# A two-block transformer forward pass on eight cores: queries of pair 1 by shared rounds, five PSUM banks for the first rounds, three loads behind the second maxima

## The chip, the cores and the metric

The kernel runs on all eight cores of one Trainium2 chip. Cores 2b and 2b+1 share batch row b: each computes the whole first block for its row and half of the query tiles of the second. The time is the device time in microseconds of the slowest core.

## The reference

x has 4 rows of 1024 tokens with 128 features. Four sublayers follow each other, each `x = layernorm(x + f(x))`:

```python
# 1: grouped attention, 8 heads, 2 latent key/value heads of width 32
q = (x @ wq).reshape(Bq, Tq, N_KV, N_REP, HEAD_DIM)
k = einsum('bkhl,ld->bkhd', (x @ wk_down)..., wk_up)
v = einsum('bkhl,ld->bkhd', (x @ wv_down)..., wv_up)
y = softmax(causal(q . k * scale)) . v ;  out = y @ wo
# 2: int8-quantized linear layer: rows of x and columns of rhs scaled to +-127, rounded, multiplied
# 3: causal attention with rotary embedding, 16 heads of width 8
# 4: gelu MLP with ternary weights
scale = maximum(mean(abs(w)), 1e-08);  w_t = clip(round(w / scale), -1, 1)
out = gelu(x @ w_t1.T + b1) @ w_t2.T + b2
```

## The kernel before

**Units of work.** The 1024 tokens are four pairs of 256 (`PAIRS`, c = 0 to 3). Sublayer 1 has eight groups, (pair, g) with g the key/value head; sublayer 3 has one group for each pair. For every group three kinds of steps run:

- `max`: TensorE multiplies a block of 128 queries with the keys up to it (L792), and VectorE reduces each row to its maximum (L1235 for blocks with the causal diagonal, L1238 for others). When all of a group's maxima are there, `split` (L1152) negates them and splits them in two parts, the round `X` (L675) transposes them, ScalarE copies them to `mrow`, and SP's queue moves them by two DMAs into two spare rows of `queries` (L612).
- `exp`: TensorE computes transposed scores with the maxima already subtracted through these rows (L808), ScalarE takes the exponent (L840), GpSimd masks diagonal blocks (L949).
- `values`: TensorE multiplies by the values into one accumulator bank (L748 to L756).

Everything else on TensorE is a *round*: a few matmuls into one PSUM bank of `ps_pt`, emptied by ScalarE, VectorE or both, after which the bank is free for a later round. There are two such banks (`PT_RING = 2`), used in turn; a round waits until the round two before it has been emptied (L766 to L769). Two further banks hold `exp` (`ps_st`), three `max` (`ps_s`), one `values` (`ps_acc`).

**Rounds of the opening.** `WQ g` (L636) folds the query weights of head group g with the key up-projection. `K (g, h)` (L640) makes the keys for half h of the tokens. `QD (g, c, jp)` (L648) makes the queries of two heads for pair c in place: ScalarE writes the high part straight into `queries` (L861), VectorE subtracts to get the low part (L1076). This direct way serves pairs 0 and 1 (`DIRECT = 2`). `Q g` (L643) makes the queries of all four heads for pairs 2 and 3 in one matmul of 512 columns into `QH` and `QL` (L857, L1070), and SP then moves them into `queries` by 12 DMAs for each g (L599), three for each head. `V` and `WVO` make the values and the folded output weights.

**Loads.** SP issues packA and xT in halves, then waits for packA's first half and issues packB (which holds w1 and w2, the MLP's weights), xr, rope and b2 (L581 to L589). After that its queue serves the moves in the order `ORDER["sp"]`.

**Order.** The order of every engine is made at build time by a list scheduler (`engine_orders`, L270). Steps form chains; each has stages on engines with assumed costs (`COST`, `CHAIN`, `LANDS`). Whenever an engine is free, the step with the highest urgency among those able to run is appended. Urgency is the longest path to the end plus hand-set weights: `BONUS` by kind, `EARLY` by step, `HOLDS` for the later stages of a round. `KEEP_WARM` puts a number of dummy matmuls (L772) ahead of a named round on TensorE, and `WARM_UP` a number ahead of everything (L762). Sublayers 2 to 4 and the norms are rounds and parts in the same scheme; the ternary weights are made on GpSimd (L1008 to L1015) after ScalarE has taken their absolute means (`abs`, L895) and a round `SUM` has added them up.

```python
            sp.wait_ge(in_A0, 16)
            sp.dma_start(packB[:, :], packB_d).then_inc(in_B, 16)
            sp.dma_start(xr[:, :, :], ...).then_inc(in_xr, 16)
            sp.dma_start(rope[:, :, :, :], rope_d).then_inc(in_rope, 16)
            sp.dma_start(b2[:, :], ...).then_inc(in_b2, 16)
            for _, name, arg in ORDER["sp"]:
```

Of the kernel before, what the change touches and what calls it, by code (L numbers as in the profile page):

```python
# [29 lines left out]
P = 128  # L30
# [3 lines left out]
PAIR = 2 * P  # L34
# [95 lines left out]
DIRECT = 2  # L130
# [15 lines left out]
def mlp_slots(first):  # L146
# [6 lines left out]
CHAIN = {"exp": 600, "values": 500, "max": 700}  # L153
LANDS = {"WQ": 4900, "K": 5000, "V": 8000, "WVO": 19500, "rhs": 19500, "abs": 19500, "QD": 5000, "Q": 5000}
DMA_TIME, DMA_ISSUE = 1800, 600
WARM_UP = 12
# [21 lines left out]
def stages(step):  # L178
# [21 lines left out]
    if a[0] == "Q":  # L200
        return COST["K"]
# [10 lines left out]
def needs_of(step):  # L212
# [39 lines left out]
    if name == "gelu":  # L252
# [3 lines left out]
        "Q": lambda: [r("WQ", arg)], "QD": lambda: [r("WQ", arg[0])], "RHS": lambda: [p("rhs")], "SUM": lambda: [p("abs")], "ternary": lambda: [r("SUM")],  # L256
# [4 lines left out]
        "KS": lambda: [r("XT", arg)] + ([p("rot", arg - 1)] if arg else []), "QS": lambda: [r("XT", arg)], "V1": lambda: [r("XT", arg)],  # L261
# [8 lines left out]
def engine_orders():  # L270
# [6 lines left out]
              rounds(("K", (0, 1)), ("Q", 0), ("K", (1, 1)), ("Q", 1)), rounds(("V", 0)), rounds(("WVO", 0))]  # L277
# [54 lines left out]
    def first_stage(k):  # L332
# [7 lines left out]
        if step[0] == "round" and len(banks) >= PT_RING:  # L340
            if banks[-PT_RING] not in held:
                return None
            start = max(start, held[banks[-PT_RING]] + HANDOFF)
        return step, start

    while any(h < len(x) for h, x in zip(heads, chains)) or waiting:
# [34 lines left out]
        else:  # L381
# [6 lines left out]
    "X": 200000, "F": 60000, "ternary": 5000, "XT": 5000, "Z": -100000, "split": 60000, "WVO": 10000, "abs": 5000, "V1": 5000,  # L388
    "norm1": -20000, "KS": 20000, "A": 60000, "FF": 5000, "norm2": -5000, "Y": 9000, "V": 5000, "norm4": 200000, "norm3": 0, "lo": 200000,
    "heads": -5000, "SUM": -5000, "gelu": 10000, "QX": 60000, "A1": 0, "XT3": 0, "own": -10000, "rot": 60000, "take": 20000, "Q": -8000,  # L390
    "hi": 0,
}
EARLY = {
    "gelu 0": 20000, "norm4 1": -1000, "exp 10": -300,
}
HOLDS = 20000
# [12 lines left out]
          ("w1", FF), ("w2", FF), ("b1", FK), ("flag", 2), ("heads", HU))  # L409
# [3 lines left out]
def two_blocks(nc, xT_d, xr_d, packA_d, packB_d, rope_d, b2_d, qrows_d, krows_d, out_d):  # L413
    ctx = ExitStack()
    with ctx:
# [28 lines left out]
        for pack, tile in ((PACK_A, packA), (PACK_B, packB)):  # L444
# [71 lines left out]
        in_A0, in_A1, in_x0, in_x1, in_xr, in_B, in_rope, in_b2, in_rows, in_rows2 = (sem(f"in_{n}") for n in (  # L516
            "A0", "A1", "x0", "x1", "xr", "B", "rope", "b2", "rows", "rows2"))
# [49 lines left out]
        def bank(name, arg):  # L567
            return ps_pt[ROUND[name, arg] % PT_RING]
# [748 lines left out]
```

## Time and profile before

| | |
|---|---|
| median of 3 runs | 237.79 us (237.31 to 240.54) |
| the profiled execution | 239.51 us |
| its span (slowest core, core 0) | 237.6 us |
| spans of the eight cores | 231.0 to 237.6 us |
| busy on core 0 | TensorE 92%, VectorE 71%, weight loads 54%, ScalarE 52%, GpSimd 33% |
| moved by DMA on core 0 | 11.59 MB, 49 GB/s over the span |

The profile is of one execution, read on its slowest core unless a core is named. Busy shares are means over stages with different limits, so the stretches matter more than the sums. The granted clock is TensorE's, as a share of its full 2.4 GHz; it has two levels, 1.2 and 2.4 GHz, and a mean between them says how long each held. "[idle before <-X]" is how long the engine stood idle before the row, and what ended that.

### The profile page before, as it was taken

Reading aid. Unit: us, or ns where it says so; the run is one execution under the profiler, and the core shown is the slowest. Engines: PE = TensorE matmul, PEld = TensorE weight load, DVE = VectorE, ACT = ScalarE, POOL = GpSimd, SP = SyncE. Lnnn points to the kernel's source line nnn. Section 1 sums busy time; section 2 is a strip of 40 time slices with the busy share of each in tenths; the row PEclk is TensorE's granted clock in tenths of the full one; section 3 lists DMA queues with packets and bytes.
Section 4 is the critical chain, followed back from the end, with each engine's and each line's share of the span. In section 5 each row is a group of like instructions: output and inputs, shape, how many; then the busy total and the mean of one; then the engine's idle time right before and its main releaser. Section 6 shows DMA issues by size and latency. Waiting matters only on the chain.

```text
span 237.6 us, 4823 instructions; the slowest of 8 cores (231.0 to 237.6 us)
## 1 busy us (share of the span) xinstructions
PE 218.6 (92%) x1543; PEld 128.6 (54%) x1544; DVE 168.6 (71%) x571; ACT 124.0 (52%) x242; POOL 77.4 (33%) x132
## 2 busy tenths in 40 slices
PE   7886999999599799999999999999799999997982
PEld 3554665455255554574464447667456665553741
DVE  0689598989959889798869869998449876012321
ACT  2234545536144374255536536765575787788320
POOL 8300201499603652314243214244621110032131
PEclk9999799999769999999999999999999999999799
DMA  6996013420000002220232223000123100000000
GB/s 158 265 138 204 3 45 78 100 50 3 1 0 3 12 1 72 62 69 1 73 81 53 51 63 78 15 3 0 25 69 81 34 5 1 3 3 0 11 22 14
DMA packets 9784, 11.59 MB, mean 49 GB/s; under 512 B 2450, under 2 KB 7442, under 8 KB 9490
## 3 DMA queue, kind: packets, MB, share of 16 engines
q1 hardware_dynamic: 9664, 11.06, 19.1%
q0 software_dynamic: 96, 0.23, 0.6%
q8 instruction: 13, 0.21, 0.4%
q14 instruction: 11, 0.09, 0.1%
HBM read 4.59 MB, written 0.26 MB: 20 GB/s over the span
## 4 chain that ended last, share of the span: by engine, by line
PE 71%; POOL 8%; DVE 7%; DMA 4%; issue 4%; ACT 4%; SPq 1%; POOLq 0%; DVEq 0%; ACTq 0%
PE ps_st L808 15%; PE ps_s L792 15%; PE ps_acc L756 10%; PE ps_acc L748 9%; DMA queries<-mrow 4%; PE ps_pt L679 2%; PE ps_pt L642 2%; PE ps_st L762 2%; PE ps_pt L736 2%; DVE scratch L1235 1%; POOL tern L1008 1%; POOL tern L1010 1%; PE ps_pt L705 1%; PE ps_pt L709 1%; POOL probs L949 1%
## 5 line engine op out<-in xcount | busy, mean ns | idle before, releaser
L840 ACT ACTIVATE probs<-ps_st 128x512 f32<-128x512 f32 x152 | 85.2, 596 | 52.5 <-PE ps_st L808 51.9
L1235 DVE CUSTOM_DVE_ANT_0 scratch<-ps_s,causal 128x256 bf16<-128x256 f32 (+3 forms) x128 | 63.5, 518 | 8.1 <-PE ps_s L792 6.6
L949 POOL TENSOR_SCALAR_AFFINE_SELECT probs<-probs 128x512 f32<-128x512 f32 (+1 forms) x40 | 21.7, 544 | 93.9 <-ACT probs L840 93.3
L1238 DVE TENSOR_REDUCE mx<-ps_s 128x1 f32<-128x512 f32 x64 | 43.9, 686 | 10.7 <-PE ps_s L792 10.1
L756 PE MATMUL ps_acc<-probs,V 128*64 128x512 f32 x128 | 35.4, 632 | 2.6 <-POOL probs L949 2.6
L792 PE MATMUL ps_s<-KT,queries 96*128 96x512 f32 (+2 forms) x96 | 34.8, 427 | 1.1 <-issue 0.6
L808 PE MATMUL ps_st<-queries,KF 102*128 102x512 f32 x80 | 33.2, 445 | 1.6 <-ACT probs L840 1.5
L792 PE MATMUL ps_s<-KF,queries 100*128 100x512 f32 (+1 forms) x96 | 32.5, 396 | 0.1
L808 PE MATMUL ps_st<-queries,KT 98*128 98x512 f32 x72 | 28.0, 434 | 3.7 <-DMA queries<-mrow 3.5
L748 PE MATMUL ps_acc<-probs,V 128*9 128x128 f32 x640 | 25.6, 279 | 0.0
L792 PEld LDWEIGHTS ps_s<-KT,queries 96*128 96x128 f32 x96 | 17.3, 198 | 14.8 <-DVE mx L1235 6.8
L792 PEld LDWEIGHTS ps_s<-KF,queries 100*128 100x128 f32 x96 | 16.7, 190 | 9.6 <-DVE mx L1235 4.8
L808 PEld LDWEIGHTS ps_st<-queries,KF 102*128 102x128 f32 x80 | 14.7, 190 | 9.5 <-ACT probs L840 6.6
L748 PEld LDWEIGHTS ps_acc<-probs,V 128*9 128x9 f32 x640 | 13.7, 91 | 11.3 <-issue 8.4
L808 PEld LDWEIGHTS ps_st<-queries,KT 98*128 98x128 f32 x72 | 13.4, 197 | 10.1 <-ACT probs L840 5.9
L847 ACT ACTIVATE OT<-ps_acc 128x512 f32<-128x512 f32 x12 | 7.2, 598 | 16.0 <-PE ps_acc L753 12.3
L973 POOL TENSOR_SCALAR var<-mv 128x2 f32<-128x2 f32 (+1 forms) x16 | 3.6, 225 | 35.6 <-DVE mv L1042 35.5
L756 PEld LDWEIGHTS ps_acc<-probs,V 128*64 128x64 f32 x128 | 6.5, 137 | 11.7 <-issue 10.5
L999 POOL TENSOR_TENSOR QHLm<-QHL,packB 128x512 fp32r<-128x512 f32 x8 | 8.3, 1042 | 8.3 <-DVE QHL L1196 5.2
L1148 DVE TENSOR_TENSOR tern<-ps_pt,tern 128x128 f32<-128x128 f32 x4 | 1.2, 292 | 13.5 <-PE ps_pt L736 13.5
L1235 DVE DVE_READ_ACCUMULATOR2_ANT mx<- 128x1 f32 x128 | 10.6, 83 | 0.1
L974 POOL TENSOR_TENSOR rstd<-var,minus_half 128x2 f32<-128x2 f32 (+1 forms) x16 | 10.2, 639 | 1.3
(149 smaller groups left out, 281.3 us busy)
## 6 DMA issues: line engine op xcount, KB each, us to landing
queries<-QHLm SPq DMA_DIRECT2D x48, 64.0 KB, 2.0
queries<-QHL SPq DMA_DIRECT2D x24, 64.0 KB, 2.0
KF<-QHL SPq DMA_DIRECT2D x48, 32.0 KB, 1.9
packB<-packB_in SPq DMA_DIRECT2D x1, 1477.0 KB, 12.5
rope<-rope_in SPq DMA_DIRECT2D x1, 1024.0 KB, 17.8
xT<-xT_in SPq DMA_DIRECT2D x2, 256.0 KB, 5.4
xr<-xr_in SPq DMA_DIRECT2D x1, 512.0 KB, 15.7
packA<-packA_in SPq DMA_DIRECT2D x1, 368.0 KB, 3.5
```

The source lines that it names most:

```text
L642: last = pe.matmul(pt[0:SPLIT_ROWS, :], parts["wk3"][:, col(g, SPLIT_ROWS)], xT[:, col(h, 512)], start=True, stop=True)
L748: last = pe.matmul(acc[BLOCK * j:BLOCK * j + HD1 + 1, P * u:P * u + P], V1[:, i, HU * u + j, :], pr[:, P * j:P * j + P], start=(u == 0 and ...
L756: last = pe.matmul(acc[64 * u:64 * u + 64, :], V0[:, i, g, :], pr, start=(i == 0), stop=False, skip_group_check=True, tile_position=(0, 64 ...
L792: pe.matmul(ps_s[m % S_RING][:, 0:wide], q, k, start=True, stop=True).then_inc(s_full, 1)
L808: pe.matmul(out[:, :], k, q, start=True, stop=True).then_inc(st_full, 1)
L840: act.activation(probs[:, e % PROBS_RING, :], ps_st[e % ST_RING][:, :], ACT.Exp, scale=SCALE[GROUPS[E_STEPS[e][0]][0]]).then_inc(st_free, 1)
L847: act.activation(OT[:, G % 2, :], ps_acc[G % ACC_RING][:, :], ACT.Copy).then_inc(acc_free, 1)
L949: return pool.affine_select(out=view, in_=view, compare_op=ALU.is_ge, fill=0.0, base=0, pattern=[[0, heads], [1, P]], channel_multiplier=-1)
L974: pool.tensor_tensor(rstd[:, k, 0:tiles], var[:, k, 0:tiles], minus_half[:, 0:tiles], ALU.pow).then_inc(rstd_ready, 1)
L999: then(pool.tensor_tensor(dst[:, :, :], src[:, s % 2, PAIR:].unsqueeze(1).to_broadcast([P, HU, P]), keep, ALU.mult))
L1235: dve.tensor_tensor_reduce(out=scratch[:, m % 2, 0:w], in0=src, in1=(causal0, causal1)[l][:, 512 - w:512], scale=1.0, scalar=LOWEST, op0=A ...
L1238: dve.reduce_max(dst, src, axis=AX.X).then_inc(s_free, 1)
```

## The change

- `DIRECT` is 1: `QD` rounds make the queries of pair 0 only. `Q` becomes `Q (g, h)` in two parts, h = 0 of 256 columns (pair 1) and h = 1 of 512 (pairs 2 and 3), each with its own eviction; a move now waits for both parts and carries three pairs, not two.
- The first 12 rounds rotate over five banks: the two of `ps_pt`, the accumulator and the two of `ps_st`. The first `values` and the first two `exp` wait until those rounds have been emptied.
- The part of packB with w1 and w2 (moved to its end), rope and b2 are issued on SP's queue after the DMAs of the second group's maxima (`LATE_LOADS = (1, 1)`). `abs` waits for the new semaphore `in_W`.
- `WARM_UP` goes from 12 to 8; `KEEP_WARM` places 30 dummies where it placed 20; assumed costs and hand-set weights of the scheduler are changed, which reorders all engines.

```diff
+FIRST_ROUNDS = 12
+FIRST_BANKS = 5
+def bank_of(n):
+    return n % FIRST_BANKS if n < FIRST_ROUNDS else (n - FIRST_ROUNDS) % PT_RING
+def uses_before(n):
+    return sum(bank_of(m) == bank_of(n) for m in range(n))
...
-DIRECT = 2
+DIRECT = 1
+Q_PARTS = ((PAIR * DIRECT, 512), (512, T))
...
-CHAIN = {"exp": 600, "values": 500, "max": 700}
-LANDS = {"WQ": 4900, "K": 5000, "V": 8000, "WVO": 19500, "rhs": 19500, "abs": 19500, "QD": 5000, "Q": 5000}
+CHAIN = {"exp": 600, "values": 600, "max": 750}
+LANDS = {"WQ": 3900, "K": 4600, "V": 8000, "WVO": 15000, "rhs": 15000, "QD": 4600, "Q": 4600}
+LATE_LOADS = (1, 1)
-WARM_UP = 12
+WARM_UP = 8
 KEEP_WARM = {
-    "F 11": 3, "A1 3": 3, "Z 3": 1, "XT3 3": 10, "H (3, 0)": 1, "O 3": 2,
+    "F 11": 3, "Z 3": 1, "XT3 3": 10, "H (3, 0)": 1, "A1 1": 4, "XT3 0": 2, "Y 0": 4, "A1 3": 1, "X 4": 1, "O 0": 1, "F 8": 1, "A 2": 1,
...
+        "abs": lambda: [(("move", "X", LATE_LOADS[0]), 6000)],
...
-              rounds(("K", (0, 1)), ("Q", 0), ("K", (1, 1)), ("Q", 1)), rounds(("V", 0)), rounds(("WVO", 0))]
+              rounds(("Q", (0, 0)), ("K", (0, 1)), ("Q", (0, 1)), ("Q", (1, 0)), ("K", (1, 1)), ("Q", (1, 1))), rounds(("V", 0)), rounds(("WVO", 0))]
...
 BONUS = {
-    "X": 200000, ... "abs": 5000, ... "norm2": -5000, ... "XT3": 0, "own": -10000, "rot": 60000, ...
+    "X": 40000, ... "abs": -100000, ... "norm2": -13000, ... "XT3": 20000, "own": -18000, "rot": -100000, ... "O": 20000,
 EARLY = {
-    "gelu 0": 20000, "norm4 1": -1000, "exp 10": -300,
+    "gelu 0": 20000, "norm4 1": -1000, "exp 10": -300, "out 1": -300, "gelu 3": 3000, "WQ 0": -1000, "WVO 0": 20000, "F 3": -60000,
+    "QS 0": 8000, "X 5": 60000, "X 6": 300, "values 10": -8000, "K (0, 1)": -20000, "A1 2": 300,
-HOLDS = 20000
+HOLDS = 400000
...
-            sp.dma_start(packB[:, :], packB_d).then_inc(in_B, 16)
+            late = WIDTH_B - 2 * FF
+            sp.dma_start(packB[:, 0:late], packB_d[:, 0:late]).then_inc(in_B, 16)
             sp.dma_start(xr[:, :, :], xr_d.rearrange("(t p) d -> p t d", p=P)).then_inc(in_xr, 16)
-            sp.dma_start(rope[:, :, :, :], rope_d).then_inc(in_rope, 16)
-            sp.dma_start(b2[:, :], b2_d.rearrange("(a n) -> a n", a=1).to_broadcast([P, D])).then_inc(in_b2, 16)
...
-                    sp.wait_ge(*freed("Q", g))
+                    sp.wait_ge(*freed("Q", (g, 0)))
+                    sp.wait_ge(*freed("Q", (g, 1)))
...
+                    if arg == LATE_LOADS[0]:
+                        sp.dma_start(packB[:, late:], packB_d[:, late:]).then_inc(in_W, 16)
+                    if arg == LATE_LOADS[1]:
+                        sp.dma_start(rope[:, :, :, :], rope_d).then_inc(in_rope, 16)
+                        sp.dma_start(b2[:, :], b2_d.rearrange("(a n) -> a n", a=1).to_broadcast([P, D])).then_inc(in_b2, 16)
...
-                    pe.wait_ge(in_x1, 16)
-                    last = pe.matmul(pt[:, :], wp0[:, arg, :], xT[:, PAIR * DIRECT:], start=True, stop=True)
+                    g, h = arg
+                    a, b = Q_PARTS[h]
+                    pe.wait_ge(*freed("WQ", g))
+                    pe.wait_ge(in_x1 if h else in_x0, 16)
+                    last = pe.matmul(pt[:, 0:b - a], wp0[:, g, :], xT[:, a:b], start=True, stop=True)
...
                     if e >= ST_RING:
                         pe.wait_ge(st_free, e - ST_RING + 1)
+                    else:
+                        pe.wait_ge(pt_free[PT_RING + ACC_RING + e], uses_of(PT_RING + ACC_RING + e))
...
                         if G >= ACC_RING:
                             pe.wait_ge(acc_free, G - ACC_RING + 1)
+                        else:
+                            pe.wait_ge(pt_free[PT_RING + G], uses_of(PT_RING + G))
```

## Rows read from the trace of the kernel before

**Rows 1.** Spans and mean granted clock: the slowest core, the cleanest core.
```profile
core 0: 237.6 us, clock 0.969
...
core 6: 231.0 us, clock 0.999
```
**Rows 2.** Stretches of core 0: us, busy of PE, PEld, DVE, ACT, POOL, clock, DMA.
```profile
25.00:30.00 5.00, 5.00 (x16) 3.33 (x14) 3.08 (x10) 2.79 (x6) 1.44 (x3) 0.68 0.02 4
60.00:65.00 5.00, 2.42 (x9) 0.91 (x9) 4.76 (x14) 1.09 (x2) 2.98 (x5) 0.73 0.01 2
65.00:70.00 5.00, 5.00 (x23) 3.31 (x21) 2.33 (x8) 2.00 (x5) 0.00 (x0) 0.59 0.00 0
...
220.00:225.00 5.00, 4.84 (x42) 3.75 (x39) 1.37 (x6) 1.95 (x3) 0.77 (x2) 0.73 0.05 13
```
**Rows 3.** The same view of core 6, the opening.
```profile
5.00:30.00 25.00, 21.83 (x94) 13.37 (x92) 19.92 (x73) 10.47 (x22) 4.15 (x9) 1.00 0.64 158
10.00:40.00 30.00, 27.10 (x141) 17.20 (x141) 27.11 (x102) 15.16 (x30) 2.97 (x6) 1.00 0.48 103
```
**Rows 4.** Chain of waits, core 0, end of its first 24 us: start, us, what.
```profile
18.44 0.80 SPq L612
...
19.29 4.79 DMA queries<-mrow
```
**Rows 5.** DMA views, core 0: 0 to 22 us; packB; moves of queries; rows of maxima.
```profile
DMA packets 2086, 4.50 MB, mean 205 GB/s; under 512 B 182, under 2 KB 1310, under 8 KB 1822
...
packB<-packB_in SPq DMA_DIRECT2D x1, 1477.0 KB, 12.5
...
queries<-QHL SPq DMA_DIRECT2D x24, 64.0 KB, 2.0
...
DMA to landing us min/median/max: 1.8/1.9/1.9
```
**Rows 6.** Timeline of TensorE, the first exponent matmul: core 0, then core 6.
```profile
24.12 0.50 PE L808 MATMUL ps_st<-queries,KT 98*128 98x512 f32 x1 [2.25 <-DMA queries<-mrow]
...
22.94 0.50 PE L808 MATMUL ps_st<-queries,KT 98*128 98x512 f32 x1 [0.53 <-DMA queries<-mrow]
```
**Rows 7.** Timelines of the start: TensorE and SP of core 0, TensorE of core 1.
```profile
5.33 0.97 PE L638 MATMUL ps_pt<-packA 128*128 128x32 f32 x8
...
4.29 0.33 SPq L586 DMA_DIRECT2D packB<-packB_in  x1
...
1.25 5.30 PE L762 MATMUL ps_st<-scratch 128*128 128x512 bf16 x12 [1.25 <-DVE scratch L1217]
6.34 0.87 PE L638 MATMUL ps_pt<-packA 128*128 128x32 f32 x5
```
**Rows 8.** Chain of waits, core 0: the second Q round.
```profile
35.88 0.86 PE ps_pt L646 x2
```
**Rows 9.** Groups by form, core 0: QD's evictions, and a 128x256 operation on VectorE.
```profile
L1076 DVE TENSOR_TENSOR queries<-ps_pt,queries 32x512 fp32r<-32x512 f32 x8 | 5.5, 684 | 0.7 <-ACT queries L861 0.5
...
L861 ACT ACTIVATE queries<-ps_pt 96x512 fp32r<-96x512 f32 x8 | 4.7, 591 | 5.7 <-PE ps_pt L653 5.7
...
L1116 DVE TENSOR_TENSOR xq<-ps_pt,rsb 128x256 f32<-128x256 f32 x4 | 1.7, 422 | 0.8 <-PE ps_pt L699 0.7
```
**Rows 10.** Core 0: rope's readers; timeline of the gap at 60 us on GpSimd and TensorE.
```profile
L1132 DVE TENSOR_TENSOR packA<-ps_pt,rope x4: 691/692/693, 80.8 to 161.4; 128x512 f32<-128x512 f32 x4
...
60.79 1.27 POOL L1015 TENSOR_TENSOR packB<-packB,tern 128x512 f32<-128x512 f32 x1
...
63.36 1.97 PE L756 MATMUL ps_acc<-probs,V 128*64 128x512 f32 x4 [2.58 <-POOL probs L949]
```
**Rows 11.** Timeline of TensorE, core 0: dummies ahead of XT3 3 and of O 3.
```profile
226.67 2.32 PE L772 MATMUL ps_pt<-causal,ident_b 128*128 128x512 bf16 x10
...
231.82 0.61 PE L772 MATMUL ps_pt<-causal,ident_b 128*128 128x512 bf16 x2 [0.20 <-ACT QHL L889]
```
**Rows 12.** Timeline of SP's queue, core 0: fifteen moves of queries.
```profile
37.30 9.64 SPq L599 DMA_DIRECT2D queries<-QHL  x15
```

More of the change, by code:

```diff
@@ L126, with uses_of @@
 ST_RING, S_RING, ACC_RING, PT_RING, PROBS_RING, NM_RING = 2, 3, 1, 2, 10, 4
-DIRECT = 2
+FIRST_ROUNDS = 12
[4 more added lines that the diff above has]
+    return sum(bank_of(m) == bank_of(n) for m in range(n))
+def uses_of(k):
+    return sum(bank_of(m) == k for m in range(FIRST_ROUNDS))
+DIRECT = 1
+Q_PARTS = ((PAIR * DIRECT, 512), (512, T))
 TAIL0 = (("round", "A"), ("round", "Y"), ("part", "norm1"), ("round", "QX"), ("round", "FF"), ("part", "norm2"), ("round", "XT"),
@@ L255, in needs_of @@
     return {
-        "Q": lambda: [r("WQ", arg)], "QD": lambda: [r("WQ", arg[0])], "RHS": lambda: [p("rhs")], "SUM": lambda: [p("abs")], "ternary": lambda: [r("SUM")],
+        "Q": lambda: [r("WQ", arg[0])], "QD": lambda: [r("WQ", arg[0])], "RHS": lambda: [p("rhs")], "SUM": lambda: [p("abs")], "ternary": lambda: [r("SUM")],
         "X": lambda: [p("split", arg)] + ([moved("X", arg - NM_RING)] if arg >= NM_RING else []),
@@ L260, in needs_of @@
         "XT": lambda: [p("norm2", arg), p("rhs")],
[L261 removed]
+        "abs": lambda: [(("move", "X", LATE_LOADS[0]), 6000)],
+        "KS": lambda: [r("XT", arg)] + ([p("rot", arg - 1)] if arg else [(("move", "X", LATE_LOADS[1]), 10000)]), "QS": lambda: [r("XT", arg)], "V1": lambda: [r("XT", arg)],
         "own": lambda: [p("norm2", arg)], "rot": lambda: [r("KS", arg), r("QS", arg)] + ([p("lo", arg - 1)] if arg else []),
@@ L339, in first_stage @@
         start = max([LANDS.get(step[1], 0)] + [done[n] + gap + (0 if gap else HANDOFF) for n, gap in needs(step)])
-        if step[0] == "round" and len(banks) >= PT_RING:
-            if banks[-PT_RING] not in held:
-                return None
-            start = max(start, held[banks[-PT_RING]] + HANDOFF)
+        if step[0] == "round":
+            last = [m for m in range(len(banks)) if bank_of(m) == bank_of(len(banks))]
+            if last and banks[last[-1]] not in held:
+                return None
+            start = max([start] + [held[banks[m]] + HANDOFF for m in last[-1:]])
+        if step == ("values", 0) or step[0] == "exp" and step[1] < ST_RING:
+            if len(banks) < FIRST_ROUNDS or any(x not in held for x in banks[:FIRST_ROUNDS]):
+                return None
+            start = max([start] + [held[x] + HANDOFF for m, x in enumerate(banks[:FIRST_ROUNDS]) if bank_of(m) == (2 if step[0] == "values" else 3 + step[1])])
         return step, start
@@ L387 @@
 BONUS = {
[L388 to L391, printed above, removed]
+    "X": 40000, "F": 60000, "ternary": 5000, "XT": 5000, "Z": -100000, "split": 60000, "WVO": 10000, "abs": -100000, "V1": 5000,
+    "norm1": -20000, "KS": 20000, "A": 60000, "FF": 5000, "norm2": -13000, "Y": 9000, "V": 5000, "norm4": 200000, "norm3": 0, "lo": 200000,
+    "heads": -5000, "SUM": -5000, "gelu": 10000, "QX": 60000, "A1": 0, "XT3": 20000, "own": -18000, "rot": -100000, "take": 20000, "Q": -8000,
+    "hi": 0, "O": 20000,
 }
 EARLY = {
-    "gelu 0": 20000, "norm4 1": -1000, "exp 10": -300,
+    "gelu 0": 20000, "norm4 1": -1000, "exp 10": -300, "out 1": -300, "gelu 3": 3000, "WQ 0": -1000, "WVO 0": 20000, "F 3": -60000,
+    "QS 0": 8000, "X 5": 60000, "X 6": 300, "values 10": -8000, "K (0, 1)": -20000, "A1 2": 300,
 }
-HOLDS = 20000
+HOLDS = 400000
 ORDER = engine_orders()
@@ L513, in two_blocks @@
         ps_pt = [psum(f"ps_pt{k}") for k in range(PT_RING)]
-        in_A0, in_A1, in_x0, in_x1, in_xr, in_B, in_rope, in_b2, in_rows, in_rows2 = (sem(f"in_{n}") for n in (
-            "A0", "A1", "x0", "x1", "xr", "B", "rope", "b2", "rows", "rows2"))
+        in_A0, in_A1, in_x0, in_x1, in_xr, in_B, in_rope, in_b2, in_rows, in_rows2, in_W = (sem(f"in_{n}") for n in (
+            "A0", "A1", "x0", "x1", "xr", "B", "rope", "b2", "rows", "rows2", "W"))
         warm_ready = sem("warm_ready")
@@ L520, in two_blocks @@
         own_done = sem("own_done")
-        pt_full = [sem(f"pt_full{k}") for k in range(PT_RING)]
-        pt_free = [sem(f"pt_free{k}") for k in range(PT_RING)]
+        pt_full = [sem(f"pt_full{k}") for k in range(FIRST_BANKS)]
+        pt_free = [sem(f"pt_free{k}") for k in range(FIRST_BANKS)]
+        pt_banks = [*ps_pt, *ps_acc, *ps_st]
         hi_done = sem("hi_done")
```

39 lines of the change are left out of this document (21 added, 18 removed), and 6 rows, old and new, of the table COST.

## The prediction

> **What bounds the kernel now.** I read the spans and clocks of all cores first. The clean core (core 6, mean clock 0.999) takes 231.0 us, the slowest (core 0, 0.969) 237.6 [rows 1]. Core 0's stretches tell where the 6.6 us between them lie: the granted clock is 0.68 in 25 to 30 us, 0.73 and 0.59 in 60 to 70, 0.73 in 220 to 225 [rows 2]. A stretch of 5 us at 0.68 loses 0.32 x 5 = 1.6 us of work; the four lose 1.6 + 1.4 + 2.0 + 1.4 = 6.4. So the time is that of a clean core plus the clock that the slowest core loses, and each loss follows a TensorE gap.
>
> Next, the opening of the clean core: between 5 and 30 us TensorE is busy for 21.8 of 25, so 3.2 are idle, and VectorE is the other loaded engine, 27.1 of 30 between 10 and 40 [rows 3]. Whatever shortens the opening moves everything behind it forward.
>
> Then the chain of waits through the opening. The first maxima are handed to the SP queue at 18.44 and land 4.79 us after issue ends, at 24.08 [rows 4], where such a row transfer takes 1.9 at the median [rows 5]. Behind it, core 0's first exponent matmul sat idle 2.25 us until 24.12; on the clean core the same wait is 0.53 [rows 6]. The cause is in the DMA view: in the first 22 us 4.50 MB move at a mean of 205 GB/s, and packB lands 12.5 us after its issue with xr, rope and b2 behind it on the same queue [rows 5], and the maxima stand behind all of these.
>
> **The change, part by part.**
>
> Warm-up, 12 dummies to 8. Behind them the first packA matmul starts at 5.33 on core 0 and at 6.34 on core 1, where the twelve take 5.30 us, 0.44 each [rows 7]. Eight at that rate end at 1.25 + 3.5 = 4.8. packA's first half has landed by 4.29, when SP, which waits for it, issues packB [rows 7]. So the first matmul moves to about 4.7: 0.6 us on core 0, 1.6 on core 1. The step behind it needs x, and no row shows when that landed ahead of its use. I take -0.8; bounds -1.6 and 0 (x late, or the clock still low when the real work starts).
>
> Pair 1's queries. Out go four QD rounds, in come two Q rounds of 256 columns. A QD round streams 2 x 256 columns, as many as a Q round of 512, which takes 0.86 on the chain [rows 8]; half is 0.43. TensorE: 2 x 0.43 - 4 x 0.86 = -2.6 us. ScalarE: four evictions of 0.59 out, two of half the columns in. VectorE: four of 0.68 out, two of 128x256 in at 0.42: -1.9 [rows 9]. As the opening is shared by TensorE and VectorE, the gain lies between 1.9 and 2.6 if the freed time is refilled, and at 0 if pair 1's maxima now wait. I take -2.6 on TensorE and put a price for waiting below.
>
> Five banks for the first twelve rounds. This removes TensorE's waits for one of two banks. Of the 3.2 us idle I take half, -1.6; bounds -3.2 and 0, since VectorE still has to empty each round in turn. The first values and the first two exponent matmuls now wait for the borrowed banks, but they come behind twelve finished rounds anyway: 0, and at most one eviction chain of 0.59 + 0.68 if not.
>
> Three loads behind the second maxima. w1/w2 (512 KB), rope (1024 KB) and b2 (64 KB) leave the head of the queue. What is ahead of the first maxima falls from 4.5 MB to 2.9 MB, done at about 14 us at 205 GB/s, before 18.44. So the 4.79 becomes about 1.9. On core 0 that is worth 2.2 us, on the clean core 0.5 [rows 6], which is within the idle time already taken; no further term. The readers of these loads are late: rope's first is at 80.8 us, and the last ternary step on w2 runs at 60.79 [rows 10]. If that cover were gone, the ternary would only be later, and the feed-forward stage, the last, is all that needs it.
>
> More bytes in the moves. The 24 moves carry 96 KB rather than 64: +0.8 MB. They are bound by issue: 15 take 9.64 us, 0.64 each [rows 12], so 96 KB makes 150 GB/s, under the 205 seen. Cost 0 alone. But pair 1's maxima now stand behind two Q rounds, a K round, an eviction and the issues, with a landing of 2.0 [rows 5], where QD went straight into place. TensorE has the maxima of both groups of pair 0, their exponents and values and V's round for cover. I take +0.7 given back; bounds 0 and +8 (the slower rival).
>
> Dummies against a falling clock. 20 become 30. In a row one costs 2.32/10 = 0.23 [rows 11], so at most +2.3, nothing where TensorE waits anyway: +1.0. The two ahead of O 3 go from the tail, where they took 0.61 in part beside the wait for the last H: -0.3 [rows 11].
>
> The planner's weights. They reorder every queue from there on (rot, X, abs down; held rounds up). TensorE's work stays, so this can only move gaps. I take 0; bounds from the waits that stand there: 2.6 us at 60 to 63, where the values wait for a mask on GpSimd that stands behind a 1.27 us ternary step [rows 10], once less or once more.
>
> Lost clock on the slowest core, 6.6 us. The 1.6 at 25 to 30 follows the wait for the first maxima and should go. Of the loss at 220 to 225, 1.4, some 0.9 should go with the dummies ahead of XT3 0 and O 0. The 3.4 at 60 to 70 I leave: ternary and masks still share GpSimd. So -2.5; bounds -5 and +2.
>
> Sum: -0.8 - 2.6 - 1.6 + 0.7 + 1.0 - 0.3 - 2.5 = -6.1 us. The profiled execution took 239.5 (span 237.6 and 1.9 around it), which gives 233.4; it lies 1.7 above the median of 237.8. The terms don't depend on which execution was profiled except for the lost clock, so I take the sum off the median: **231.7**.
>
> **Rivals.**
>
> More: the loss at 60 to 70 goes too, as the new dummies (four ahead of Y 0, one ahead of X 4) and the later ternary may fill that gap. That is 3.4 more: 228.3. For it: the loss follows one gap of 2.6 us. Against: the ternary keeps its eight long steps, and no dummy helps where a mask is late.
>
> Given back: the opening gets shorter, but VectorE, 90% busy from 10 to 40 on the clean core, sets when the scores are ready, and the clock falls as often at other places. Then start, half the rounds and no clock remain: -0.8 - 1.3 + 0.0 = -2.1, 235.7. For it: VectorE's load [rows 3]. Against: 1.9 us of that work goes.
>
> Slower: the late loads stand in front of the moves. If the order puts the second maxima ahead of the moves of the first group, then 1.6 MB enter the same queue before pair 1's queries: 1600/205 = 7.8 us of transfer ahead of them, just as 4.79 stood where 1.9 is usual [rows 4, 5]. VectorE, without scores for some 8 us, pays it back at 90% load, and a TensorE gap brings low clock, as in 60 to 70 (3.4). That is 231.7 + 7.8 + 3.4 = 242.9. It decides from the point where fewer than half of the first group's 12 moves are issued before the second maxima. Against: the moves need only the Q rounds, which can run as soon as x is there, and the second maxima come late: even the first are at 18.44 now.
>
> The page "DMA: Bandwidth & Descriptors" of the Trainium skill (Queues, rings and completion order) says that on each DMA engine descriptors are consumed in ring order. By that rule a move issued behind the three loads waits for all of them, which makes the 242.9 above; the landing of 4.79 behind packB agrees [rows 4].
>
> That the change doesn't do what it says: on the clean core the late landing costs only 0.53 us [rows 6], so the move of the loads alone may be worth little outside core 0. This is within "given back".
>
> **How the numbers follow.** Forecast 0.55, more 0.12, given back 0.22, slower 0.11. Faster by over 2% means under 233.0, about what a measurement of this kernel can tell from no change. Of the forecast's own range, 228 to 235, four fifths lie below: 0.44; with all of "more" and a little of "given back" 0.58. Slower by over 2% is over 242.6: half of the slower rival and a trace of the rest, 0.07. The rest is 0.35. The range must leave out at most 2 in 10: from 226.5 (beyond the "more" case) to 238 (the near part of the slower rival).
>
> **What would show it.** Right: the first exponent matmul starts before 20 us and its maxima land about 2 us after issue; the matmuls of the QD rounds are half as many; VectorE is 1 to 2 us lighter in the opening; the last Q round comes some 4 us earlier than 35.88; a clean core takes about 227.5. Wrong: a TensorE gap of more than 2 us in 20 to 35 that ends on a DMA of queries<-QHL; low clock there; a clean core at 230 or more; or the clean core shorter but the slowest still 6 us behind it.

## The result and the profile after

The changed kernel takes 244.09 us (median of 4 executions, 243.24 to 244.62) against 238.04 for the kernel before, run beside it: a ratio of 1.0227 (95% interval 1.0179 to 1.0275), so 2.3% slower where 231.7 us was forecast. The profiled execution took 243.24 us. Every ratio in this document leaves out the executions in which the cores of one die ran at a lower clock and took longer than the other's.

Spans and mean granted clocks: core 3, the slowest, and two that lost least clock. In the kernel before the slowest had 237.6 us at 0.969, the cleanest 231.0 at 0.999 [rows 1].

```profile
core 0: 237.7 us, clock 0.970
...
core 3: 241.2 us, clock 0.952
...
core 7: 239.1 us, clock 0.971
```

There is no clean core any more: all eight lose clock. The stretches of core 3 show where (columns as in [rows 2]):

```profile
25.00:30.00 5.00, 3.98 (x18) 2.21 (x16) 4.34 (x15) 1.95 (x4) 0.63 (x1) 1.00 0.65 154
30.00:35.00 5.00, 5.00 (x21) 3.02 (x22) 1.87 (x7) 0.60 (x1) 0.00 (x0) 0.54 0.31 37
35.00:40.00 5.00, 3.09 (x15) 1.86 (x11) 1.90 (x9) 1.68 (x3) 0.81 (x2) 0.78 0.90 324
40.00:45.00 5.00, 2.31 (x6) 1.59 (x6) 1.40 (x5) 0.74 (x2) 0.10 (x1) 0.56 1.06 222
45.00:50.00 5.00, 4.52 (x15) 2.38 (x15) 1.71 (x8) 2.06 (x6) 0.54 (x1) 0.50 0.02 4
...
65.00:70.00 5.00, 4.42 (x25) 2.27 (x25) 4.72 (x13) 1.84 (x4) 3.58 (x6) 1.00 0.02 5
...
220.00:225.00 5.00, 3.64 (x51) 2.83 (x50) 1.88 (x7) 4.17 (x8) 1.26 (x4) 1.00 0.07 16
```

At 65 to 70 and 220 to 225, where before lost clock [rows 2], it is 1.00. From 30 to 50 the clock is low, TensorE is busy for 2.31 us of the five from 40 to 45, and VectorE is busy for 1.4 to 1.9 us of each five where the clean core had some 4.5 [rows 3]. DMA is near full from 35 to 45 (0.90 and 1.06). SP's queue on core 3:

```profile
19.92 1.49 SPq L642 DMA_DIRECT2D queries<-mrow  x2
21.53 7.83 SPq L629 DMA_DIRECT2D queries<-QHL  x12
29.40 2.54 SPq L642 DMA_DIRECT2D queries<-mrow  x2
31.99 0.54 SPq L644 DMA_DIRECT2D packB<-packB_in  x1
32.57 0.42 SPq L646 DMA_DIRECT2D rope<-rope_in  x1
33.04 0.43 SPq L647 DMA_DIRECT2D b<-b_in  x1
33.57 9.89 SPq L629 DMA_DIRECT2D queries<-QHL  x12
```

The order is first maxima, 12 moves of the first group, second maxima, the three loads, 12 moves of the second group. Issue to landing (min, median, max) of the twelve moves ahead of the loads, of the first three behind them, and of rope:

```profile
L629 SPq DMA_DIRECT2D queries<-QHL x12: 585/586/714, 21.5 to 28.8; - x12
DMA to landing us min/median/max: 2.2/2.2/3.5
...
L629 SPq DMA_DIRECT2D queries<-QHL x3: 651/837/1227, 33.6 to 35.7; - x3
DMA to landing us min/median/max: 6.9/6.9/7.8
...
DMA to landing us min/median/max: 8.5/8.5/8.5
```

Moves of the same 96 KB land after 2.2 us ahead of the loads and after 6.9 behind them (medians). Rope, issued at 32.6, lands at 41.1; the third of the second group's moves, issued at 35.7, lands at 42.6. Who waits for that stands in TensorE's timeline:

```profile
24.69 1.10 PE L677 MATMUL ps_pt<-xT,packA 128*96 128x512 f32 x2 [1.30 <-DVE wvo L1122]
...
29.16 2.61 PE L694 MATMUL ps_pt<-packA,xT 128*128 128x64 f32 x16 [0.87 <-DVE QHL L1114]
42.69 1.09 PE L829 MATMUL ps_s<-KT,queries 96*128 96x384 f32 x2 [4.60 <-issue]
```

The 4.60 us stand ahead of the first scores of pair 1's second group, which need the first three of these moves, and end with the third one's landing (42.6, then 42.69). The view names "issue", that is, nothing it can see; the landing times name the transfer. On the other seven cores the same wait is 1.85 to 4.84 us. The clock has already fallen before it, at 30 us, behind waits of 1.30 and 0.87 us for VectorE; that part isn't the loads'. VectorE pays with the same wait (waits of 5 to 50 us: total, times, longest):

```profile
DVE scratch L1279 <- PE ps_s L829: 13.1, 6, 4.4
```

VectorE sat 13.1 us without scores here; in the same stretch of the kernel before the same wait comes to 1.6 us on core 6. A part of what was forecast is there too: the first exponent matmul runs at 22.69 on core 3 with no DMA wait, where before it stood at 24.12 behind 2.25 us [rows 6]. It was to start before 20 us.

### The profile page after: what moved, and what is told of

Same layout as the page of the kernel before. It is cut to its first block, busy times and chain, and to the rows that moved or that the text cites. A ratio compares the mean times of both kernels' runs of the same rounds, so it can differ in the third digit from the quotient of the medians.

```text
span 241.2 us, 4811 instructions; the slowest of 8 cores (237.7 to 241.2 us)
## 1 busy us (share of the span) xinstructions
PE 220.4 (91%) x1538; PEld 130.2 (54%) x1538; DVE 165.4 (69%) x569; ACT 121.4 (50%) x240; POOL 77.1 (32%) x132
## 4 chain that ended last, share of the span: by engine, by line
PE 76%; DVE 8%; issue 7%; ACT 4%; POOL 3%; POOLq 0%; DVEq 0%; ACTq 0%
PE ps_s L829 16%; PE ps_st L847 16%; PE ps_acc L793 13%; PE ps_acc L785 8%; PE ps_pt L716 3%; PE ps_acc L790 2%; DVE scratch L1279 2%; PE ps_pt L746 2%; PE ps_pt L809 2%; PE ps_st L799 1%; PE ps_pt L727 1%; PE ps_pt L742 1%; PE ps_pt L773 1%; PE ps_pt L677 1%; PE ps_pt L694 1%
## 5 line engine op out<-in xcount | busy, mean ns | idle before, releaser
L881 ACT ACTIVATE probs<-ps_st 128x512 f32<-128x512 f32 x152 | 84.3, 596 | 56.4 <-PE ps_st L847 56.1
L829 PE MATMUL ps_s<-KT,queries 96*128 96x512 f32 (+2 forms) x96 | 35.7, 440 | 5.6 <-issue 4.9
L793 PE MATMUL ps_acc<-probs,V 128*64 128x512 f32 x128 | 36.3, 647 | 1.7 <-POOL probs L991 1.2
L847 PE MATMUL ps_st<-queries,KF 102*128 102x512 f32 x80 | 32.6, 444 | 1.9 <-ACT probs L881 1.9
L829 PE MATMUL ps_s<-KF,queries 100*128 100x512 f32 (+1 forms) x96 | 31.4, 386 | 0.0
L847 PE MATMUL ps_st<-queries,KT 98*128 98x512 f32 x72 | 28.6, 447 | 0.3 <-ACT probs L881 0.3
L829 PEld LDWEIGHTS ps_s<-KT,queries 96*128 96x128 f32 x96 | 18.2, 210 | 18.2 <-issue 9.5
L785 PE MATMUL ps_acc<-probs,V 128*9 128x128 f32 x640 | 24.3, 274 | 0.5 <-POOL probs L991 0.5
L1015 POOL TENSOR_SCALAR var<-mv 128x2 f32<-128x2 f32 (+1 forms) x16 | 3.6, 224 | 37.0 <-DVE mv L1084 36.6
```

The lines of the kernel that those rows point to most:

```text
L785: last = pe.matmul(acc[BLOCK * j:BLOCK * j + HD1 + 1, P * u:P * u + P], V1[:, i, HU * u + j, :], pr[:, P * j:P * j + P], start=(u == 0 and ...
L793: last = pe.matmul(acc[64 * u:64 * u + 64, :], V0[:, i, g, :], pr, start=(i == 0), stop=False, skip_group_check=True, tile_position=(0, 64 ...
L829: pe.matmul(ps_s[m % S_RING][:, 0:wide], q, k, start=True, stop=True).then_inc(s_full, 1)
L847: pe.matmul(out[:, :], k, q, start=True, stop=True).then_inc(st_full, 1)
L881: act.activation(probs[:, e % PROBS_RING, :], ps_st[e % ST_RING][:, :], ACT.Exp, scale=SCALE[GROUPS[E_STEPS[e][0]][0]]).then_inc(st_free, 1)
```

## The experiments

Each ratio is to the kernel before, run on the same chip; a difference of two ratios is turned into us with 238.

The theory after reading the trace: the three loads stand on SP's queue ahead of the second group's moves, and pair 1, whose queries the change sends through those moves, waits for them. Rivals: the moves themselves are too slow for pair 1; the loads cost by their traffic, wherever they are; the shorter warm-up or the new orders cost it.

**The loads back at the head, every order kept (e1).**

```diff
             sp.dma_start(xr[:, :, :], ...).then_inc(in_xr, 16)
+            sp.dma_start(packB[:, late:], packB_d[:, late:]).then_inc(in_W, 16)
+            sp.dma_start(rope[:, :, :, :], rope_d).then_inc(in_rope, 16)
+            sp.dma_start(b2[:, :], ...).then_inc(in_b2, 16)
...
-                    if arg == LATE_LOADS[0]:
...
```

> The changed kernel, but w1/w2, rope and b2 are issued at the head of SP's queue again, behind xr, as before the change; the order of all engines stays. Theory 'loads in front of moves' (1.6 MB stand between the second maxima and the second group's 12 moves, and hold them up): the 4.6 us gap of TensorE at 38 to 43 us shrinks under 1 us, VectorE's 4.4 us wait with it, the low clock in 40 to 50 goes; the first maxima land 2 to 4 us later than in the changed kernel; net -3 to -6 us against its 244.1, so 238 to 241. Theory 'the moves themselves' (pair 1's queries now need two rounds, 12 issues of 0.65 us and a landing, with the second maxima behind them): gap and low clock stay, 243 to 246.

Measured: ratio 1.006 (1.0006 to 1.0114). The landing of the second group's twelve moves on its slowest core:

```profile
L632 SPq DMA_DIRECT2D queries<-QHL x12: 585/586/657, 32.1 to 39.3; - x12
...
DMA to landing us min/median/max: 2.2/2.2/2.3
```

They land in 2.2 us and the wait of 4.60 is gone: three issues moved back give 1.0227 - 1.006 = 1.7%, or 4.0 us of 238. Yet this kernel stands 1.4 us above the kernel before, not 6 below it: the rest of the forecast is missing as well.

**The loads behind the last move (e2).** The same three issues after the 24th move.

> The changed kernel, but the three loads are issued behind the last of the 24 moves of queries; order otherwise kept. 'Loads in front of moves': the second group's moves land 2 to 3 us after issue instead of up to 7.8, the gap at 38 to 43 falls under 1.5 us, net -4 to -6 us, 238 to 240. 'The moves themselves': at most -1, 243 to 244. A bound to watch: the absolute means on ScalarE wait for w1/w2, which now lands at about 45 us, and the exponents behind them on ScalarE could stall.

Measured: 1.0226 (1.0148 to 1.0304). No score of the second group waits for a move (on the slowest core, 1, one of the first group still waits 1.31 us), but w1 and w2 are now late for ScalarE's absolute means, which stand in its queue ahead of exponents, and TensorE waits for them (ScalarE's line, then TensorE's):

```profile
46.18 0.63 ACT L936 ACTIVATE tern<-packB 128x512 f32<-128x512 f32 x1 [3.53 <-DMA packB<-packB_in]
...
47.66 0.56 PE L707 MATMUL ps_pt<-wsc,ones 128*128 128x2 f32 x2 [2.39 <-ACT tern L936]
```

So w1 and w2 have a reader at 43 us that the forecast, which looked at the ternary steps at 60 us, passed over. In the changed kernel itself it costs nothing: on core 3 they land at 38.0 and are read from 45.15 on.

**Pair 1's queries in place again, the loads left late (e3).** `DIRECT = 2` with `Q_PARTS = ((512, 512), (512, T))`; no Q round of 256 columns.

> The changed kernel with DIRECT = 2 again: pair 1's queries by QD rounds straight into place, 64 KB moves, four rounds of shared queries; late loads, five banks, dummies and weights stay, and the scheduler orders anew (the second maxima go right behind the first, the loads behind both, then the moves). 'The moves themselves': TensorE has no gap over 2 us in 20 to 50 and no low clock there, -7 to -11 us, 233 to 237. 'Loads in front of moves' alone: the moves of pairs 2 and 3 are now the ones behind the loads and are needed later, so -4 to -6, 238 to 240. If neither and the new weights are at fault: 242 or more.

Measured: 1.025 (1.0172 to 1.0329). The order changes with it: both maxima come first, then the loads, and all 24 moves stand behind them:

```profile
30.32 0.43 SPq L646 DMA_DIRECT2D b<-b_in  x1
31.51 5.99 SPq L628 DMA_DIRECT2D queries<-QHL  x9
...
40.18 0.77 PE L828 MATMUL ps_s<-KT,queries 96*128 96x512 f32 x1 [3.60 <-issue]
```

The wait only changes its victim: it stands ahead of a score at 36.6 us (by the order one of pair 2, whose queries the moves now carry). Its third move lands at 40.1, after 7.1 us.

This run has a partner, e6 (below), which differs from it in the place of the three loads alone: there they are at the head, the order is the same, the moves of that stretch land after 2.0 to 2.1 us, and the ratio is 1.0049. So the place of the loads costs 2.0% here too, 4.8 us, with pair 1's queries in place. The cost doesn't need pair 1 to go through the moves; it needs a score that reads a moved query before the move has landed. And "the moves are too slow" falls, as the same moves do no harm in e6.

**Twelve dummies of warm-up again (e5).** `WARM_UP = 12`.

> The changed kernel with 12 dummies at the start instead of 8. If eight are too few (core 3 of the changed kernel ran its first weights, keys and queries in 1.88, 2.00 and 1.90 us where a core with the clock up takes 0.97, 1.08 and 1.10): the real work starts 0.5 to 1.5 us later and runs fast, +0 to -1.5 us. If the shorter start is a gain that the wait at 38 us swallows: 0 within noise, as the opening ends in a wait either way. If it is a plain gain: +0.7 to +1.5.

Measured: 1.0231 (1.0175 to 1.0287), the same as with eight. The opening ends in the wait for the moves either way, so this doesn't price the warm-up where nothing waits.

**w1 and w2 at the head, rope and b2 behind the last move (e7).**

```diff
             sp.dma_start(xr[:, :, :], ...).then_inc(in_xr, 16)
+            sp.dma_start(packB[:, late:], packB_d[:, late:]).then_inc(in_W, 16)
...
+                    if arg == (KV0 - 1, REP - 1):
+                        sp.dma_start(rope[:, :, :, :], rope_d).then_inc(in_rope, 16)
+                        sp.dma_start(b2[:, :], ...).then_inc(in_b2, 16)
```

> The changed kernel with w1 and w2 back at the head of SP's queue (behind xr), and rope and b2 behind the last of the 24 moves; every order is that of the changed kernel. No load then stands between the moves, and 1.1 MB less stands ahead of the first maxima than in e1_head. Theory (the cost of the late loads is their place ahead of the second group's moves): no TensorE gap near 42 us and the time is e1_head's or up to 1.5 us better: 238 to 239.6, ratio 1.000 to 1.006. Rival (late loads cost by DMA traffic anywhere in 20 to 45 us): about half of the 4 us stays, 241.5, ratio 1.014. If rope behind the moves makes its reader wait (the rotation at about 80 us in the kernel before), it is later there; I expect no such wait.

Measured: 1.0152 (1.0079 to 1.0224); the rival's number. But the trace gives another reason than traffic. On its slowest core, SP's queue and the matmul that waits:

```profile
39.49 0.57 SPq L632 DMA_DIRECT2D rope<-rope_in  x1
40.12 0.44 SPq L633 DMA_DIRECT2D b<-b_in  x1
40.60 2.05 SPq L646 DMA_DIRECT2D queries<-mrow  x2
...
47.35 1.19 PE L846 MATMUL ps_st<-queries,KT 98*128 98x512 f32 x2 [3.49 <-DMA queries<-mrow]
```

The next thing on the queue is the third maxima, and 4 KB of them now wait for 1 MB of rope. On the other cores this wait is 0.76 to 4.53 us.

**Rope and b2 behind the fifth maxima (e13, run twice).** The two issues under `if arg == 4` of the maxima, issued at 58.6 to 63.3 us on the eight cores, with nothing behind them on the queue until 70.8 or later; w1 and w2 as in e7.

> The changed kernel with w1 and w2 at the head of SP's queue, and rope and b2 behind the rows of the fifth maxima (at about 55 us, where DMA is near idle until 70); every order is that of the changed kernel. Theory: what the late loads cost is paid by whatever stands behind them on the queue (the second group's moves in the changed kernel, the third maxima in e7_w_head, where TensorE waited 1.65 us for them), and here nothing early stands behind them. So e7_w_head's 1.015 falls by that wait and its low clock, some 3 us: 237.5 to 239.6, ratio 0.997 to 1.006. Rival: the orders of the changed kernel, not the loads, are what keeps it from the forecast, and a load anywhere costs nothing more: ratio stays at 1.012 or above.

> e13_rope_x4 once more, in more rounds, beside the kernel with the filled gap: its first call gave too few undisturbed runs for an interval. Theory of the late loads' place: ratio 0.997 to 1.006. Rival: 1.012 or above.

Measured: in the first run a single execution counts (237.75 us; its trace is read below), so it has no interval; in the second 1.0011 (0.9953 to 1.0069). From 1.0227: the place of the loads costs 2.2%, 5.1 us, and the cost is gone where nothing early stands behind them on the queue. That is the theory; loads of the same bytes cost nothing that can be measured at this place, though here they run at a later time.

**The kernel before with rope and b2 moved (e14 and e19).** Nothing else of the change; behind the fifth maxima, and behind the second.

> The kernel before, with nothing of the change but rope and b2 moved behind the rows of the fifth maxima. Theory (the first maxima wait behind packB, xr and rope at the head): the 2.25 us of the first exponent matmul on the slowest core and the 1.6 of clock behind it go, 234.5 to 237, ratio 0.985 to 0.995. Rival (the late landing is hidden on most cores, or the next wait takes its place): ratio 0.997 to 1.004.

> The kernel before, with rope and b2 behind the second maxima and nothing else (w1 and w2 stay in packB). In the order of before all 24 moves stand behind these loads, but they carry pairs 2 and 3 alone, whose first scores run after 45 us; pair 1's queries go straight into place. Theory (the late loads hurt the changed kernel because it made pair 1 depend on the moves): no TensorE gap at 38 to 45 us, within 1 us of e14_before_rope_x4 and before: ratio 0.994 to 1.004. Rival (loads in the queue cost by themselves, whatever the moves carry): 2 us slower, ratio 1.008 or above.

Measured: 0.9982 (0.9937 to 1.0027) and 0.9971 (0.9918 to 1.0024). Two things follow. Behind the second maxima, ahead of all 24 moves, 1.1 MB costs the kernel before nothing. The moves are late here too (on core 7 of e19 the first three, issued at 30.7 to 32.2, land after 4.6 to 5.2 us), but they land by 36.8 and the first score of pair 2 starts at 37.73, not after 45 us as the expectation had it: they are in time by about 1 us. In e3 the same score is due at 36.6, and its moves, behind 1.6 MB, land at 40.1. So neither late loads nor moved queries cost by themselves; a landing behind its first reader does. And the early landing of the first maxima, worth 2.25 us on one core of before, is worth nothing on the slowest of eight, as the other cores lose their clock elsewhere (e14's slowest core has 235.4 us at 0.978, one of six that stand above 233.5). With w1 and w2 late as well, the order of before would make ScalarE wait on loads that stand behind its own results; that wasn't tried.

**Where is the rest of the forecast?** Pair 1 by QD rounds again in e1 (e6) and with e13's loads (e17):

> The changed kernel with the three loads back at the head of SP's queue and pair 1's queries made by QD rounds again (DIRECT 2: four QD rounds in place of two Q rounds of 256 columns, moves of two pairs, 64 KB). To be set beside e1_head (loads at the head alone, 239.6 us by its ratio of 1.006). Theory of the prediction: the shared rounds save 2.6 us of TensorE and give 0.7 back, so this is about 1.9 slower than e1_head: 241.5, ratio 1.014. Rival, moves: the 24 moves of 96 KB, each group's behind a Q round more, hold pair 1's maxima back by more than the rounds save, so this is 1 to 3 us faster than e1_head: 236.5 to 238.5, ratio 0.994 to 1.002. Third, no bound there: within 0.5 us of e1_head, ratio 1.004 to 1.008.

> e6_d2_head (QD rounds for pair 1, five banks, new weights and dummies, loads at the head; 1.005) with rope and b2 behind the rows of the fifth maxima. Theory: the first maxima land earlier and nothing early stands behind the loads: 236 to 238.5, ratio 0.992 to 1.001. Rival (no wait there to remove): as e6_d2_head, 1.002 to 1.008.

Measured: 1.0049 (1.0015 to 1.0083) against e1's 1.006, and 1.0088 (1.0033 to 1.0143) against e13's 1.0011. Pair 1's shared rounds are worth nothing in the first comparison and 1.8 us in the second, and the intervals overlap: between 0 and 2 us, where 1.9 was forecast.

Five banks, one part alone in the kernel before (e16), and taken out of e1 (e9):

> The kernel before with five banks for its first twelve rounds and nothing else of the change: warm-up, loads at the head, pair 1's QD rounds, the scheduler's costs, weights and dummies are those of before. The prediction's term was -1.6 us, between 0 and -3.2: ratio 0.987 to 1.000. Theory by e9_head_b2 against e1_head: the banks are worth 5.7 us: 0.976. Rival: the old weights then put other steps first, so the gain is lost again: ratio 1.000 to 1.015, with idle time on TensorE or VectorE somewhere in 20 to 70 us.

> The changed kernel with the three loads at the head of SP's queue and the first rounds on two banks again. To be set beside e1_head (1.006). Theory of the prediction: five banks save 1.6 us (between 0 and 3.2), so this is 241.2, ratio 1.013. Rival: VectorE empties the rounds one after the other anyway, and with the borrowed banks the first exponents and values have to wait, so the banks are worth nothing: 239.0 to 240.0, ratio 1.003 to 1.008. The scheduler reorders the opening here, three moves ahead of the second maxima in place of twelve, so a difference below 1 us isn't read.

Measured: 1.0038 (0.999 to 1.0086) and 1.0301 (1.0193 to 1.0409). Alone the banks bring nothing; without them the weights chosen for five give an order 2.4% worse. e9 changes that order, so it doesn't price the banks.

The old weights and dummies together in e1 (e12), and the old dummies alone in e13, all orders kept (e20: the old `KEEP_WARM` line):

> The changed kernel's structure (shared rounds of pair 1, five banks, warm-up of 8) with the three loads at the head of SP's queue, and the scheduler's costs, landing times, hand-set weights and dummies of the kernel before. To be set beside e1_head (1.006). The prediction put the weights at 0 (within 2.6 either way), the dummies at +0.7 and the clock that they keep at -0.9: 239.6, within 1 us, ratio 1.002 to 1.010. Rival: the new weights and dummies cost the opening what is missing there, so this is 2 us or more faster: ratio at most 0.997. Third: they are what keeps the clock up from 60 us on, so without them the low clock of 60 to 70 and 160 to 175 comes back and this is 2 to 4 us slower: ratio 1.014 to 1.023.

> e13_rope_x4 with the dummies of the kernel before (20 in place of 30, at the old places); all orders are the same. Theory (the new dummies keep the clock up from 60 us on, where before loses 1.4 to 6 us on all but one core and e13_rope_x4 loses next to nothing): low clock comes back on most cores somewhere in 55 to 70, 155 to 175 or 215 to 225, and this is 1 to 4 us slower than e13_rope_x4: 239 to 242. Rival (the new orders, not the dummies, close those gaps): same as e13_rope_x4 or up to 1 us faster, since ten dummies of 0.23 us are gone: 236.5 to 238.5.

Measured: 1.0218 (1.0111 to 1.0325) against 1.006, and 1.0127 (1.007 to 1.0184) against 1.0011. So the dummies are worth 1.2%, 2.8 us, and most of what e12 loses. Core 0 with the old ones:

```profile
55.00:60.00 5.00, 2.77 (x10) 0.87 (x9) 4.90 (x11) 0.84 (x2) 4.77 (x6) 0.74 0.00 0
...
170.00:175.00 5.00, 4.68 (x31) 2.12 (x35) 0.81 (x3) 2.96 (x8) 1.33 (x4) 0.51 0.32 80
```

and core 0 of e13, the same stretches:

```profile
55.00:60.00 5.00, 3.62 (x19) 2.01 (x18) 4.90 (x14) 2.37 (x6) 4.77 (x6) 1.00 0.00 0
...
170.00:175.00 5.00, 5.00 (x60) 3.01 (x61) 2.38 (x6) 3.43 (x7) 1.10 (x2) 1.00 0.28 67
```

**Dummies in the gap ahead of pair 1's scores (e18).** In e13's first run cores 0, 4 and 6 still wait 1.75, 1.85 and 1.72 us for the first group's moves, and the clock falls behind it. (It also falls to 0.50 in 30 to 35 on cores 2 and 3, which wait 0.17 at most there.) Core 4, TensorE:

```profile
26.97 0.64 PE L828 MATMUL ps_s<-KT,queries 96*128 96x384 f32 x2 [1.85 <-issue]
...
28.64 3.67 PE L693 MATMUL ps_pt<-packA,xT 128*128 128x64 f32 x16 [0.92 <-DVE QHL L1113]
```

Core 1 of the same execution comes to these scores without the first wait; V's round takes 2.00 there, its clock is 0.999 and its span 231.5 us:

```profile
27.07 0.64 PE L828 MATMUL ps_s<-KT,queries 96*128 96x384 f32 x2
...
28.99 2.00 PE L693 MATMUL ps_pt<-packA,xT 128*128 128x64 f32 x16 [0.87 <-DVE QHL L1113]
```

So six dummies were put ahead of the first head's scores. The wait stands ahead of the second head's, one Q round later, and what the dummies push back moves into it:

```diff
+                        if (c, g, j, t, k0) == (1, 0, 0, 0, 0):
+                            for _ in range(6):
+                                pe.matmul(ps_s[m % S_RING][:, :], ident_b[:, :], ...)
                         if t == 0 and k0 == 0:
```

> e13_rope_x4 with six dummy matmuls ahead of the first maxima of pair 1, where TensorE waits 1.75 us for the first group's moves at 26 to 28 us; in e13_rope_x4 the granted clock then falls to 0.50 in 30 to 35 on most cores and V's round takes 3.46 us in place of 2.00. Theory (that low clock is the price of the wait for the moves, and with it the slowest core's distance to the clean one): the clock stays up there on most cores and the time falls by 2 to 3 us against e13_rope_x4: 234.5 to 236.5, ratio 0.985 to 0.994. Rival (the later waits of 0.92 and 1.3 bring the clock down all the same, or VectorE is what is late): no change against e13_rope_x4, 237 to 238.5, ratio 0.996 to 1.003.

Measured: 0.9886 (0.9828 to 0.9943): 3.0 us below e13, 2.7 below the kernel before, and so faster than both. Three cores of its profiled execution, one that took longer (240.65 us), and core 0's timeline:

```profile
core 0: 230.4 us, clock 0.994
...
core 6: 230.2 us, clock 1.000
core 7: 237.5 us, clock 0.978
```

```profile
24.50 1.24 PE L821 MATMUL ps_s<-causal,ident_b 128*128 128x512 bf16 x5
...
27.54 0.65 PE L831 MATMUL ps_s<-KT,queries 96*128 96x384 f32 x2 [0.30 <-issue]
...
29.21 2.00 PE L693 MATMUL ps_pt<-packA,xT 128*128 128x64 f32 x16 [0.91 <-DVE QHL L1116]
```

V's round is back at 2.00 and the wait is 0.30. Three cores of this execution (1, 5 and 7) still end at 237.0 to 237.5, with low clock in 30 to 40; the four executions that the ratio counts (234.56 to 237.45 us) have next to none: the mean of their 32 clocks is 0.997, against 0.979 in e13's second run and 0.983 in the kernel before. So the gain is clock. The smaller opening shows nothing at full clock: cores at 0.998 or above take 229.0 to 232.9 us here (median 231.5) and 230.7 to 232.1 in the kernel before beside it (median 231.2), where 227.5 was forecast.

## Why the prediction was wrong

**The step that failed is the fourth: "Three loads behind the second maxima", with "no further term".** It looked at what the loads leave (the first maxima, which gained as said) and at who reads them (rope at 80 us, the ternary at 61), and not at what stands behind them where they go. The moves stand there; they land after 6.9 us in place of 2.2, TensorE waits 4.60, and the place costs 5.1 us in all (e13 against the change; 4.8 by e3 against e6). It is a little under half of the miss: 6.1 us less were forecast and 2.3%, 5.4 us, more came, 11.5 in all. The rest lies in the other terms below, as e13, without this cost, stands level with the kernel before. The step also overlooked a reader, the absolute means that read w1 and w2 at 43 us; that costs in e2, not in the changed kernel.

The slower rival had this mechanism, with 0.11. That its 242.9 us come near the 244.09 measured is luck: it added 11.2 us to a forecast whose other gains didn't come, and the place costs 5.1. Its transfer time was near (7.8 us forecast, landings of 6.9 to 7.8 measured). Its condition was wrong. It was to decide by the moves of the *first* group that come behind the second maxima. All twelve came ahead of them, so by that condition the rival had fallen; it struck through the second group's twelve, for which the condition had no place. The sentence against it, that the moves come early because the Q rounds can run as soon as x is there, holds for half of them: the second group's were issued from 33.6 on. So the sign that was named, a gap in 20 to 35, was looked for too early; the gap came at 38.

The page "DMA: Bandwidth & Descriptors" of the Trainium skill (Queues, rings and completion order) says that descriptors are consumed in ring order on each DMA engine. By that rule a move's descriptors come up only behind those of the loads; the trace agrees, with 2.2 us ahead and 6.9 behind, and e7 agrees with the 3.49 us that TensorE waits for 4 KB behind rope.

Of the other terms:

- Warm-up, -0.8 forecast, nothing measured (e5, where the later wait would hide it). The first matmul did move forward, to 4.64 us on core 0, as the step said (4.7). But both reasons that the step gave for a bound of 0 came true: on core 0 the next round then waits 0.64 us for x, and on cores 3, 4, 6 and 7 the rounds behind eight dummies run at half speed, on none of the eight with twelve (timeline of TensorE, core 3, then e5's core 3):

```profile
4.63 1.88 PE L673 MATMUL ps_pt<-packA 128*128 128x32 f32 x8
6.33 2.00 PE L677 MATMUL ps_pt<-xT,packA 128*96 128x512 f32 x2
```

```profile
6.34 1.12 PE L673 MATMUL ps_pt<-packA 128*128 128x32 f32 x8
7.30 1.08 PE L677 MATMUL ps_pt<-xT,packA 128*96 128x512 f32 x2
```

- Pair 1's rounds, -2.6 and +0.7: between 0 and -1.8 measured. The work left as counted, and +0.7 for waiting was too small: with harmless loads there is still a wait of 1.85 us for the first group's moves, and the low clock behind it. What e18 gets back, 3.0 us, is a measure of both. The forecast took a landing of 2.0, and most moves keep to 2.2; but the wait ends on one that took 4.1, issued at 22.7 and landed at 26.9, just before the score at 26.97 (core 4 of e13, its 24 moves):

```profile
L630 SPq DMA_DIRECT2D queries<-QHL x24: 585/600/1964, 19.4 to 37.5; - x24
...
DMA to landing us min/median/max: 2.1/2.2/4.1
```

  From 22 to 28 us the core's DMA also loads instructions (one transfer, 0.02 MB in the DMA view). On core 1 no such load falls in that stretch, the moves keep to 2.3 us at most, and nothing waits. No run moves that load, so it is a suspect and not a shown cause.
- Five banks, -1.6: nothing alone (e16), 0 being an end of its range.
- Dummies, +1.0 and -0.3, and -0.9 for the clock they keep: together they are worth -2.8 (e20 against e13). Their cost is hidden in waits, and the clock that they keep is what the rival "more" priced at 3.4.
- Lost clock, -2.5: the places named did recover and more (1.00 on all cores at 60 to 70 and 220 to 225), but new gaps at 25 to 50 us took it away again, as the prediction's last part had it for a gap in 20 to 35.
- The weights, 0 within 2.6: e12 less e20's share leaves 1.6% - 1.2% = 0.4%, about 1 us of gain, within the intervals.

## What to carry to other kernels

A load that is moved later on a queue has to be priced by the queue position it takes: list every transfer behind it up to the next idle stretch, and who needs each one first. A longer landing is free only while it stays ahead of its first reader: by about 1 us in e19, and missed in e3, where the same reader came 1 us sooner behind more bytes. Where a gap can't be closed, cheap matmuls in it can be worth more than the gap itself, as 1.4 us of dummies gave back 3.0.

## What the runs showed of the hardware

The granted clock doesn't follow the length of the gap alone. Behind 1.85 and 0.92 us of waiting core 4 of e13 ran at 0.50 in 30 to 35 us (V's round 3.67 us in place of 2.00), while core 6 of the kernel before waited longer and kept its clock (its timeline, then its stretch). Core 0, with the same 2.58 us at the same place, lost it, 0.73 and 0.59 [rows 2, 10].

```profile
61.23 1.08 PE L756 MATMUL ps_acc<-probs,V 128*64 128x512 f32 x4 [2.58 <-POOL probs L949]
```

```profile
60.00:65.00 5.00, 3.77 (x25) 2.24 (x25) 4.65 (x17) 1.89 (x4) 0.99 (x2) 1.00 0.00 2
```

On core 3 of the changed kernel the round at 6.33 us took 1.8 times as long as on core 0 (2.00 against 1.10), while the view shows a granted clock of 1.00 for both cores in 5 to 10 us; there the matmuls' durations say more than the clock column.
